# Feature-major Q and K, 2 KB bias packets, an earlier mask and new order tables in a two-layer attention kernel

### Which function is being tuned?

```python
def L0(src, mask, timestep, bias, ...):          # L3 is the same with its own weights
    emb = silu(sin_emb(timestep)) @ W_ada + b_ada
    scale, shift = split(emb[:, None, :], 2)
    x = ln(src) * (1.0 + scale) + shift
    q, k, v = (heads(x @ W + b) for W, b in ((Wq, bq), (Wk, bk), (Wv, bv)))   # (B, 16, 512, 8)
    scores = einsum('bhqd,bhkd->bhqk', q / sqrt(8), k) + bias
    probs = softmax(where(mask, -inf, scores))
    x = x + (merge(einsum('bhqk,bhkd->bhqd', probs, v)) @ Wo + bo)
    h = ln(x) * g2 + beta2
    return x + (gelu2(h @ W1 + b1) @ W2 + b2)    # gelu2(x) = x * sigmoid(1.702 x); hidden 512

def L1(x, e, ...):   # one of 8 experts for each batch element
    r = gelu(x @ Wi[e] + bi[e]) @ Wo[e] + bo[e] + x
    return ln(r) * gamma[e] + beta[e]

def L2(x, theta, phi):  # pairs of features rotated by theta and phi
```

### What was edited?

- The columns of Wq and Wk are reordered on GpSimd from (head, feature) to (feature, head) order (`wq_d`, `wk_d`), and the biases come once more in that order (`vec_d`). The scratch holds each part with its rows in that order, so the four heads of a step lie side by side: runs of 4 KB. Q needs one DMA in a step and K three, where each needed three.
- The bias tile has its query tile outside its slot, so a partition receives four pieces of 2 KB for a head, where it received one of 8 KB.
- Half of the mask goes to SyncE's queue, ahead of the first bias tiles; three of the six first bias tiles are loaded between the first stack loads. The second layer's Q, K and V weights are loaded early.
- ScalarE computes one sine early, and does the first square before the sine of the angles.
- The bias of the FFN's first layer is held over 128 rows, all but three of them zero.
- All four order tables are new. The first reciprocal root on GpSimd stands behind the copies of the first layer's weights.

```diff
 PE_ORDER = (
-    "......sssssssTsTsTTss..sTsTsTsTTs",
...
-    "ssCsTTsT...CsssTFTTTTTsTsTssTTTTTTCCCCsssTFssT",
-    "sTsTTTsTssTsTsTTsTssTsTTTCCCCsssTFssT",
...
+    "......sssssssTTTTsss..ssTTTTsssTTTTs",
...
+    "sssFT.TssTTsCs...TTTsssCCTCssFsTTTTsssTTTTTTTTCC",
+    "sssCsCsssFTTTsss.Ts.TTT.Tsss.sTTT.Ts",
...
-        hid_bias = sb("hid_bias", [PARTS, 2, F], BF16)
+        hid_bias = sb("hid_bias", [P, 2, F], BF16)
...
-        bias = sb("bias", [P, BIAS_HEADS, QT, S])
+        bias = sb("bias", [P, QT, BIAS_HEADS, S])
...
-        scratch_q = [nc.dram_tensor(f"scratch_q{b}", (2, PARTS, P, PARTS, S), BF16, kind="Internal").ap() for b in range(B)]
-        scratch_k = [nc.dram_tensor(f"scratch_k{b}", (2, P, PARTS, S), BF16, kind="Internal").ap() for b in range(B)]
+        scratch_q = [nc.dram_tensor(f"scratch_q{b}", (2, PARTS, PARTS, P, S), BF16, kind="Internal").ap() for b in range(B)]
+        scratch_k = [nc.dram_tensor(f"scratch_k{b}", (2, PARTS, P, S), BF16, kind="Internal").ap() for b in range(B)]
...
-                            sp.dma_start(scratch_q[b][l, p], qk_parts[:, p, 0:1, :].to_broadcast([P, PARTS, S])).then_inc(parts_out, 16)
+                            sp.dma_start(scratch_q[b][l, p].rearrange("j r n -> r j n"),
+                                         qk_parts[:, p, 0:1, :].to_broadcast([P, PARTS, S])).then_inc(parts_out, 16)
                         else:
-                            sp.dma_start(scratch_k[b][l, :, p, :], qk_parts[:, p, 1, :]).then_inc(parts_out, 16)
+                            sp.dma_start(scratch_k[b][l, p], qk_parts[:, p, 1, :]).then_inc(parts_out, 16)
...
-                h0 = i * G
+                h0 = (i % IB) * G
+                heads = slice(i * G, (i + 1) * G)
+                src = scratch_q[b][l].rearrange("i j (d h) n -> (i j d) h n", h=H)
+                sp.dma_start(q_stack[0:KP, heads, :], src[:, h0:h0 + G, :]).then_inc(stacks_in[i], 16)
+                src = scratch_k[b][l].rearrange("j (d h) n -> (j d) h n", h=H)
                 for p in range(PARTS):
                     rows = slice(p * PARTS * HD, (p + 1) * PARTS * HD)
-                    for stack, src in ((q_stack, scratch_q[b][l, p]), (k_stack, scratch_k[b][l])):
-                        sp.dma_start(stack[rows, h0:h0 + G, :], src.rearrange("(h d) j n -> (d j) h n", d=HD)[
-                            :, h0 - b * H:h0 - b * H + G, :]).then_inc(stacks_in[i], 16)
+                    sp.dma_start(k_stack[rows, heads, :], src[:, h0:h0 + G, :]).then_inc(stacks_in[i], 16)
...
             qkv_weights(0)
+            load_mask(sp, range(QT // 2, QT))
+            sp.dma_start(vec_d[:, :, :], a["vec"].rearrange("(h d) l v -> d h (l v)", d=HD)).then_inc(vec_in, 16)
             sp.dma_start(x[:, 1, :], a["x_t"][1]).then_inc(x_in[1], 16)
-            for head in range(BIAS_HEADS):
-                sp.dma_start(bias[:, head, :, :], bias_of(head)).then_inc(bias_in[head], 16)
+            qkv_weights(1)
             sp.dma_start(w_ada[:, 1, :], a[f"{LAYERS[1]}_cond_W_ada"]).then_inc(ada_in[1], 16)
+            for head in range(BIAS_HEADS - 3):
+                first_bias(head)
...
-            load_block(0)
+            load_stacks(0)
+            for n in range(3):
+                first_bias(BIAS_HEADS - 3 + n)
+                load_stacks(1 + n)
...
+            nc.gpsimd.memset(hid_bias[:, :, :], 0.0).then_inc(fill_done, 1)
+            for l in range(2):
+
+                pool.wait_ge(qkv_in[l], 16 * 4)
+                for dst, w in ((wq_d, wq), (wk_d, wk)):
+                    nc.gpsimd.tensor_copy(dst[:, l, :].rearrange("p (d h) -> p d h", h=H),
+                                          w[:, l, :].rearrange("p (h d) -> p d h", d=HD)).then_inc(by_feature, 1)
+                if l == 0:
+                    rsqrt(0)
...
-                pe.wait_ge(qkv_in[k // B], 16 * 4)
+                pe.wait_ge(by_feature, 2 * (k // B) + 2)
...
-                nc.tensor.matmul(bank, hid_bias[:, l, c * P:(c + 1) * P], ones_bf[0:PARTS, :], start=True, stop=False)
+                nc.tensor.matmul(bank, hid_bias[:, l, c * P:(c + 1) * P], ones_bf[:, :], start=True, stop=False)
...
-                dve.wait_ge(vec_in, 16)
+                dve.wait_ge(vec_in, 32)
```

More of the change, by code:

```diff
@@ L67 @@
 PE_ORDER = (
-    "......sssssssTsTsTTss..sTsTsTsTTs",
[L69 to L74, removed]
-    "ssCsTTsT...CsssTFTTTTTsTsTssTTTTTTCCCCsssTFssT",
-    "sTsTTTsTssTsTsTTsTssTsTTTCCCCsssTFssT",
-    "sTs.TT.sssT.sTs.sTsTsTsT.sTssTTT........CC....Css",
@@ L78 @@
[L78 to L83, removed]
+    "......sssssssTTTTsss..ssTTTTsssTTTTs",
+    "ssssTTTTsssTTTTsssCsCsTTTsTssCTTTTs",
+    "ssCsssFsTTTsCTTTTTsssCsCTTTTsssCssTTTT",
+    "sssTTTTsssFCssCTTTTsTsTTTsssCsCsTTTTs",
@@ new lines @@
+    "ssFssTTTTsssCTTTTsssCsCTTTTsssCssTTTT",
+    "sssTTTTsssFCssC.TTT.TTT.TTs.ssCssCs.sTTTT........s",
+    "ssF....TTTsTssCssCs....TTT.TTTss.TTsssC.ssCTT.TTs.",
+    "sssFT.TssTTsCs...TTTsssCCTCssFsTTTTsssTTTTTTTTCC",
+    "sssCsCsssFTTTsss.Ts.TTT.Tsss.sTTT.Ts",
+    "sss........TTT....TsssCCssCssC....TTT.TTTss.TTsssTT.TsT",
+    "ssF.sTT.TTsssC.sTTTTs...TTTsssCTCCsssFsTTTsT",
+    "ssssTTTTsssCTTTTsssCsCTTTTsssCssTTTT",
+    "sssTTTTsssFCssCTTTTsTsTTTsssCsCsTTTTs",
+    "ssFssTT.TTs.TTT.sssCsC.TsTTTTsss.CssCTT........TTs",
@@ L84 @@
+    "ssFssTTTTsssCTTTTsssCsCTTTTsssCssTTTT",
+    "sssTTTTsssFCsTTTTsssCsCTTTTsssCssTTTTFTTTTCCCCF.............",
 )
 DVE_ORDER = (
[L87 to L102, removed]
+    "............................m.....m.m.mr.m.m.m.r.m.m.mmmrmmmrm",
+    "mmmmrmmmrmmmmmrmmmrm",
+    "mmmmrnmmmrmmmmrmmmmmr",
+    "mmmrmmnmmmrmmmmrmmmrm",
+    "mnmmmrmmmrmmmmrmmmmmr",
+    "mmmrmmnmmmr..m.mmmrm.m..mr.....mn",
+    "m..m...mmrmmmmr..mm.mmr.m.mmr.m.",
+    "mmnmr.m.mm.m.r.....mmmmnrmmmmmr",
@@ L103 @@
+    "mmmmrmmnmrmmmm.rm..mmmr.m..",
+    "mmm.r.........mmmmmrmm..mmr.mmm.r.mn",
+    "mm.m.rmmm.m.rm.......mmmmrmnmmmr",
+    "mmmmrmmmrmmmmrmmmmmr",
+    "mmmrmmnmmmrmmmmrmmmrm",
+    "mnmmmrm.m.mmrm.mmmr.m..mmr.....m",
+    "mnmmmrmmmrmmmmrmmmmmr",
+    "mmmrmmnmmrmmmmrmmmmmrnn...........",
 )
 ACT_ORDER = (
[L106 to L121, removed]
+    ".............hEEEEhEEEhEEEEEhEEhEEh",
+    "EEEEhEEEEEEEEchhEEEE",
+    "EEEEhEEEEhcEEhEEEEEEh",
+    "EhEEEEEEEhcEEEEhEEEhE",
+    "EEEEhEEEEhcEEhEEEEEEh.h",
+    "EEEEEE.EEhcEEEE....hEE.hhEE",
@@ L122 @@
+    "EEE.EEEEEhcEE.EEhEEEEh..",
+    "EE..EEchEEEhEEEhEEEEEEch",
+    "EEE.hEEEE.EhEEEEh....EEEE.chh",
+    "EEE.EEEhEEEEEEh.EEEEh",
+    "EEEEh....EEEEchEEEEhEEEhE",
+    "EEEEhEEEEhcEEhEEEEEEh",
+    "EhEEEEEEEhcEEEEhEE.hEE.",
+    "EEEhEEEEEhcEE....EEhEEEhE",
+    "EEEEhEEEEhcEEhEEEEEEh",
+    "EEEEhEEEEhcEEEhEEEEEc......",
 )
@@ L129 @@
     "pppppppp",
-    "pppp.pppp",
-    "pppp.pp.pp",
+    "ppppp.ppp",
+    "ppppp.ppp.",
+    "pppppppp",
+    "pppppp.pp",
+    "pppppp.pp",
+    "pp.pppppp",
     "pppppppp",
     "pppppppp",
[L134 to L138, removed]
+    "ppppp.ppp",
     "pppppppp",
@@ L245, in build @@
         vec = sb("vec", [P, 2, NVEC])
-        wq, wk, wv = (sb(n, [P, 2, D]) for n in ("wq", "wk", "wv"))
+        vec_d = sb("vec_d", [P, 2, NVEC])
+        wv, wq_d, wk_d = (sb(n, [P, 2, D]) for n in ("wv", "wq_d", "wk_d"))
         w_ada = sb("w_ada", [P, 2, 2 * D])
@@ L286, in build @@
         ctx_tok = sb("ctx_tok", [P, QT, IB, G * HD])
+        wq, wk = (ctx_tok[:, 2 * n:2 * n + 2, :, :].rearrange("p l i n -> p l (i n)") for n in range(2))
         ctx_t, y, centred, squares = (sb(n, [P, S]) for n in ("ctx_t", "y", "centred", "squares"))
@@ L318, in build @@
         stacks_in = [sem(f"stacks_in{i}") for i in range(NI)]
-        key_rows_in, out_done = map(sem, ("key_rows_in", "out_done"))
-        fill_done, scal_f, ident_ready, ctx_clear = map(sem, ("fill_done", "scal_f", "ident_ready", "ctx_clear"))
+        key_rows_in, out_done, by_feature = map(sem, ("key_rows_in", "out_done", "by_feature"))
+        fill_done, scal_f, ident_ready, ctx_clear, table_in = map(
+            sem, ("fill_done", "scal_f", "ident_ready", "ctx_clear", "table_in"))
         scalars_ready, angle_in, angle_step, sines_ready, decay_ready, silu_step, emb_ready, ada_ready = map(
@@ L374, in bias_of, with load_mask @@
             return a["bias"][n:n + 1].rearrange("a p t k -> (a t p) k").rearrange("(p t) k -> p t k", t=QT)
+        def load_mask(queue, tiles):
+            for c in tiles:
+                rows = slice(c * P // QT, (c + 1) * P // QT)
+                for b in range(B):
+                    queue.dma_start(mask_u8[rows, b * QT:(b + 1) * QT, :],
+                                    a["mask"][:, b * QT + c, :].rearrange("(r t) s -> r t s", t=QT)).then_inc(mask_in, 16)
         block = ctx.enter_context(nc.Block())
@@ L401, in load_stacks, with load_block, first_bias @@
                 b = i // IB
-                h0 = i * G
+                h0 = (i % IB) * G
[3 more added lines that the diff above has]
```

(69 more changed lines are left out.)

### What did one profiled run look like?

One profiled execution on the slowest core, in us unless ns is written; L12 is line 12 of the kernel. 1 busy time (PEld: TensorE's weight loads), 2 busy tenths in 40 slices (PEclk: granted clock), 3 DMA queues, 4 the chain that ended last, 5 costly groups with the idle time before them and its releaser, 6 DMA issues.

```text
span 428.5 us, 6729 instructions
## 1 busy us (share of the span) xinstructions
PE 366.3 (85%) x2202; PEld 220.6 (51%) x2202; DVE 279.1 (65%) x1022; ACT 232.6 (54%) x395; POOL 147.0 (34%) x151
## 2 busy tenths in 40 slices
PE   3553589999999999995789999999298999999577
PEld 1323265745757347572647535765174638556222
DVE  2451799996969477975457846796358948781122
ACT  2240256868777366593555635676185728677211
POOL 1003346653645113623334502533135514450000
PEclk9965879999999999999797999999799999999758
DMA  6996979999956125488993503759896617640000
GB/s 182 389 354 135 228 180 296 323 367 364 320 205 226 54 101 193 164 305 326 178 346 133 198 1 102 291 174 381 210 260 265 235 52 282 234 173 0 0 0 24
DMA packets 34731, 88.38 MB, mean 206 GB/s; under 512 B 5312, under 2 KB 25350, under 8 KB 26504
## 3 DMA queue, kind: packets, MB, share of 16 engines
q10 hardware_dynamic: 9512, 61.35, 39.0%
q1 hardware_dynamic: 25184, 26.59, 23.0%
HBM read 81.03 MB, written 6.82 MB: 205 GB/s over the span
## 4 chain that ended last, share of the span: by engine, by line
PE 52%; issue 22%; DVE 10%; DMA 9%; SPq 2%; ACT 2%; ACTq 2%; POOL 1%; POOLq 0%; DVEq 0%
PE ring L811 14%; PE score L801 9%; PE ctx_acc L822 7%; DMA scratch_k<-work 5%; PE ring L713 5%; PE ring L764 3%; DMA k_stack<-scratch_k 3%; PE ring L670 2%; DVE bias L1128 2%; DVE row_max L1121 2%; PE ring L721 2%; PE ring L775 2%; PE ring L684 2%; PE ring L664 1%; PE ring L712 1%
## 5 line engine op out<-in xcount | busy, mean ns | idle before, releaser
L507 POOL TENSOR_TENSOR bias<-row_max,bias 128x512 f32<-128x512 f32 x128 | 131.9, 1048 | 199.6 <-DVE row_max L1121 199.4
L1121 DVE CUSTOM_DVE_ANT_0 bias<-score,bias 128x512 f32<-128x512 f32 x256 | 165.9, 684 | 32.8 <-issue 32.8
L600 ACT ACTIVATE probs<-ring 128x512 f32<-128x512 f32 x256 | 140.9, 602 | 64.7 <-PE ring L811 62.4
L811 PE MATMUL ring<-const,bias 128*128 128x128 f32 x1024 | 144.5, 280 | 0.6 <-ACT bias L592 0.5
L811 PEld LDWEIGHTS ring<-const,bias 128*128 128x128 f32 x1024 | 126.2, 146 | 18.9 <-issue 3.3
L801 PE MATMUL score<-k_stack,q_stack 73*128 73x512 bf16 x256 | 92.7, 400 | 25.8 <-DMA k_stack<-scratch_k 16.0
L801 PEld LDWEIGHTS score<-k_stack,q_stack 73*128 73x128 bf16 x256 | 28.1, 117 | 69.0 <-DVE row_max L1121 33.9
L822 PE MATMUL ctx_acc<-probs,v 128*9 128x512 f32 x512 | 60.7, 593 | 0.2 <-ACT probs L600 0.2
L592 ACT ACTIVATE bias<-bias,row_max 128x512 f32<-128x512 f32 x64 | 45.6, 724 | 19.8 <-DVE row_max L1121 19.4
L1128 DVE TENSOR_SCALAR bias<-bias,row_max 128x512 f32<-128x512 f32 x64 | 41.2, 644 | 0.5
L478 POOL TENSOR_TENSOR rstd<-rstd,minus_half 128x4 f32<-128x4 f32 x10 | 10.1, 1010 | 61.7 <-DVE rstd L929 61.7
(11 more groups left out here) (102 smaller groups left out, 241.5 us busy)
## 6 DMA issues: line engine op xcount, KB each, us to landing
bias<-in_bias_dram ACTq DMA_DIRECT2D x58, 1024.0 KB, 5.9
bias<-in_bias_dram SPq DMA_DIRECT2D x6, 1024.0 KB, 14.7
scratch_q<-work SPq DMA_DIRECT2D x12, 384.0 KB, 4.0
q_stack<-scratch_q SPq DMA_DIRECT2D x48, 96.0 KB
k_stack<-scratch_k SPq DMA_DIRECT2D x48, 96.0 KB
scratch_k<-work SPq DMA_DIRECT2D x12, 128.0 KB, 3.9
w<-in_L_cond_W_dram SPq DMA_DIRECT2D x4, 256.0 KB, 13.1
x<-in_x_t_dram SPq DMA_DIRECT2D x2, 256.0 KB, 5.0
```

The lines of the kernel that those rows point to most:

```text
L507: nc.gpsimd.tensor_tensor(tile, top.to_broadcast([P, S]), tile, ALU.subtract).then_inc(shift_pool, 1)
L600: nc.scalar.activation(probs_of(step, j, c), bank_of(("turn", n)), ACT.Exp, scale=-1.0).then_inc(probs_ready, 1)
L811: mm = nc.tensor.transpose(bank[:, t * P:(t + 1) * P], bias[:, head % BIAS_HEADS, t, c * P:(c + 1) * P], ident)
L1121: nc.vector.tensor_tensor_reduce(bias[:, slot, t, :], score[:, m % BANKS, :], bias[:, slot, t, :], 1.0, LOWEST, ALU.add, ALU.max, row_max[ ...
```

### What were the times without the change?

| what | value |
|---|---|
| median of three runs | 428.51 us (426.32 to 433.37) |
| profiled execution: time, span | 430.38 us, 428.5 us |
| TensorE busy | 366.3 us (85%), mean granted clock 0.92 |
| VectorE, ScalarE, GpSimd busy | 279.1 us, 232.6 us, 147.0 us |
| bias loads, ScalarE's queue | 58 of 1024 KB, median 5.9 us to landing |
| stores of Q and K parts | 12 of 384 KB and 12 of 128 KB, medians 4.0 and 3.9 us |
| stack loads | 96 of 96 KB |
| first score matmul starts | 47.3 us |

### What was expected?

TensorE was taken to bound the middle, busy 366.3 of 428.5 us. From 428.5, 18 us off for both boundaries, 2 off for the opening and 3 added for the tables gave 411.5, say 412 us, range 399 to 426.

### Faster or slower?

Change in run time: -3.0%.

The changed kernel takes 414.44 us (median of four runs, 413.35 to 417.91), against 428.91 us for the kernel before in the same comparison. The ratio is 0.970, with a 95% interval of 0.961 to 0.978: faster by 3%. The profiled execution took 413.35 us, with a span of 411.6 us where it was 428.5.

The account below looks back on a forecast made before the run.

Parts of the forecast that it names:

- first crossing: Second layer's Q and K through DRAM, first batch element: 11.64 us store, 4.53 us load; 4 to 5 and 2 to 3 off.
- each boundary: Start of the second layer's two batch elements: about 7 us each from shorter crossings, about 2 more for clock, 18 for both.
- the kept clock: TensorE's clock around the second layer's two starts, fallen to 0.86 and 0.93: about 2 us at each if not lost.
- the two weak windows of 50 us: Stretches around the second layer's two starts: TensorE busy only 42.40 and 39.91 of 50 us, clock 0.86 and 0.93.
- tables that may fit less well: New order tables: a charge of 3 us in case they fit less well than thought.
- the bias packets: Bias stream cut into 2 KB packets: stores should pass sooner, part of 4 to 5 us off a store.
- My rival to the other side: 2 KB packets slow bias, scores starve in every step, weight copies hold the opening: 436 us; slower had chance 0.08.
- the FFN bias rows: Bias rows of the FFN: said to change nothing that could be priced.
- The opening: Kernel start: the mask wait goes, GpSimd's weight copies give about 2 us back; net gain 2 us.
- The wait for the mask: Opening: 4.09 us wait for key-mask sums, as ScalarE waited 8.4 us for the mask; goes with the mask first.
- GpSimd's copies: Opening: four copies of weights ahead of the first reciprocal root, giving about 2 us back.
- Late bias slots: Late slots cost VectorE much of its 32.8 us of unexplained waits; shorter crossings and new tables should return some.

### Why was the prediction right, and which of its steps were not?

**The main cause.** The kernel is 14.5 us faster (428.9 to 414.4) mainly because TensorE no longer waits for Q and K of the second layer on their way through DRAM, and this needs both the new order tables and the new layout of the stack loads (runs of 4 KB, four loads for a step). Before, score matmuls waited 7.7 and 8.3 us for a stack load; after the change, not at all. With the new tables alone in the kernel before, the time was 427.8 us: one wait was gone, the other had grown to 12.5 us. With the old tables put back into the changed kernel, it was 427.9 us, with waits of 5.9 and 4.8 us. With the bias in 8 KB pieces, putting back either partner alone cost 12.1 us (old tables: 406.9 to 418.9) or 6.5 us (1 KB runs in six loads for a step: 407.0 to 413.5). Whether the length of the runs or the number of the loads does it was not separated.

**How the tables do it.** They act in two ways. One is cover. Between the last projection of a block's values and the first score that needs its stacks, the old tables give TensorE 12 scores, 16 groups of transposes, 5 context groups and 2 context transposes, for either batch element. By the chain of before (a score 0.22 us, a group of transposes or a context transpose 0.44, a context group 0.98) that is 15.5 us. The trace agrees: the values ended at 182.6 us and the stall began at 198.5. The new tables give the second element 24 scores, 24, 7 and 1, or 23.1 us, and no kernel with them waited there. The first element gets only 14.4 us, less than before, so cover is not what helps it.

The other way is the time at which bias loads start, which the tables also set. In the kernel before, four bias loads of 1 MB left beside the first crossing's stores, and from the issue of the last store to the first stack load it was 11.7 us. With the new tables alone in that kernel it was 6.6 us, and in the changed kernel, where one bias load left in that time, 3.5 us. The bias loads then run beside the stack loads. In 1 KB runs the issue of the 24 stack loads stretched from 10.7 us (198.47 to 209.16, in the kernel before) to 18.8 us (205.13 to 223.97, with the new tables alone). In 4 KB runs the 16 stack loads of the changed kernel left from 202.08 to 209.20 us, and TensorE did not wait. That the bias loads are what slows the stores and the 1 KB loads is read from their times in these traces; no run moved them alone.

**Total and boundaries.** I forecast 412 us, 399 to 426, and 414.4 was measured. I took 9 us off each boundary for shorter crossings and the kept clock. The waits that went were 7.7 and 8.3 us. In the two weak windows of 50 us, TensorE's busy time rose by 4.7 and 7.4 us, and the clock went to 1.00 in both. That is the right place and kind of gain, somewhat over-sized. But I gave the shortening to the layout and the 2 KB packets and charged 3 us for tables that may fit less well. The tables carry 13.5 us in the changed kernel (427.9 against 414.4), and they alone shortened the first store's part from 11.7 to 6.6 us. The tail, for which I forecast nothing, is 5.2 us shorter. In its last FFN the clock rose to 2.4 GHz in the third of four chunks, where all four ran at 1.2 before. With the new tables alone the tail was 37.2 us long, with the old ones in the changed kernel 38.0, and 42.1 before, so its gain isn't assigned to one part.

**The step that failed: the bias packets.** I counted the 2 KB packets as a gain, because stores pass between them sooner. The store's part is true but small. From the issue of the last store to the first stack load it was 3.5 us with them and 4.5 us without, 1.1 us of wait on TensorE. With the old tables it was 7.1 us with them and 12.7 without. The Trainium skill, "DMA: Bandwidth & Descriptors", section "Queues, rings and completion order", says that each DMA engine takes turns between queues packet by packet; the direction of these gaps agrees. What I missed is the other side of it. From 60 to 100 us the DMA engines are full, with SyncE's queue loading weights beside the bias. ScalarE's queue moved 7.76 MB of bias there with 2 KB packets and 9.14 with 8 KB, and a bias tile landed 18.7 to 21.3 us after its issue in place of 13.7 to 17.3 (8.6 to 10.0 in the kernel before). VectorE waited up to 4.92 us for one, and TensorE behind it was busy for 34.89 us, where it had been 38.61; its clock fell to 0.91 in that window. With 8 KB pieces in the changed kernel the time was 407.0 us. So this part of the change costs 7.5 us. Of the 7.7 us between the two traces, 3.6 us lie in the tail, where the clock differed and no bias is loaded; how much of that the packets cause isn't known.

The packets are not the whole cause of late tiles. With 8 KB pieces they still landed about 4 to 7 us later than in the kernel before, and with 8 KB pieces and the old tables TensorE was busy for only 34.45 us of the window, in a trace of that kernel's slowest execution. What else in the change slows the loads in that stage was not tried.

The issue has a price too. One bias load holds ScalarE's queue for 547 ns in place of 334, and three were held for 3.90 to 5.20 us. That is not what makes the hole: with the old tables put back into the changed kernel no issue took over 0.61 us, and VectorE waited 5.47 us for a late tile and TensorE was busy for only 33.05 us of the same window. What the held issues add was not measured apart.

My rival to the other side was that 2 KB packets slow the bias stream where the DMA engines are already full and scores starve in every step. Its mechanism came true in the crowded stage from 60 to 100 us, and not in every step: from 100 us on, TensorE was busy for over 47 of each 50 us until 350. The kernel was faster all the same, because the gain at the boundaries was larger.

**The step that was left at nothing: the FFN bias rows.** I wrote that they change nothing I can price. With three rows again the kernel took 421.0 us, 6.5 us more than 414.4. A chunk of the FFN's first layer takes 1.37 us with 3 rows and 1.08 us with 128, 4.6 us for 16 chunks, which is what the two traces differ by (4.4 us); the other 2 us of the medians are not explained. The price stood in the trace of before: the weight load of the three-row bias had 10.9 us of idle time without a visible releaser. The Trainium skill, "TensorE: Matmul & The Clock Gate", section "Step-by-step: what each phase is for", says that a weight load's time depends on its columns and not its rows. The load itself agrees (91 ns with 3 rows, 96 to 98 with 128), while the idle time in front of it does not follow the columns.

**The opening** was forecast at 2 us net, and the first score starts 3.2 us earlier (47.3 to 44.15). The wait for the mask went as forecast. GpSimd's copies cost about 0.4 us, not 2: the root's input was ready at 10.5 us and it started at 10.93.

**Late bias slots.** I hoped that VectorE's 32.8 us of waits without a releaser would shrink with the shorter crossings. They did outside the hole, from 30.4 to 17.7 us. From 60 to 100 us they grew from 2.4 to 10.9 us, and the total was 28.6 us; with 8 KB pieces it was 20.5.

Two misses lay on either side of the sum: the packets (forecast as part of a gain, a loss of 7.5 us) and the FFN bias (forecast at zero, a gain of 4.6 to 6.5). They nearly cancelled, so that the total came out this close is partly luck. What the old tables would do with 1 KB runs beside the rest of the change wasn't tried, so the share of tables and runs isn't a sum of two numbers.

### What carries over to other kernels?

When data must cross through DRAM between stages, compare two times: the work that the order gives the busiest engine between producing and needing it, and the crossing itself. Then look at what else loads at that moment. An order of instructions also decides when buffers come free and loads start, and so what the crossing has to share the DMA engines with. More cover or a faster crossing may show little in the time alone; change them together and test each with the other in place.

Cutting a stream into smaller pieces gives other queues more of the DMA engines, and that cuts both ways. Look at how long the stream's own loads take to land where the engines are full, and whether its consumer waits for them. Look at the issue times too, on the queue of an engine that also computes. When two things go wrong at one moment, look for a run that has only one of them before naming the cause.

A product with very few rows isn't cheap beside full ones: look for idle time of the weight load in front of it.

### What did the runs show of the hardware?

- The issue of a 1 MB load of 512 pieces took 547 ns; with the DMA engines full (share 1.02) single ones took up to 5.20 us in one kernel, and in another, at a share of 1.03, none over 612 ns. Of the same bytes in 128 pieces it was 334 ns and at most 377 ns (share 1.00).
- From 59 to 80 us, beside weight loads on the other queue, 1 MB loads of 512 pieces landed 18.7 to 21.3 us after their issue, and of 128 pieces 13.7 to 17.3 us, in kernels that differ in nothing else.
- On SyncE's queue an issue of a 96 KB load in 1 KB runs was held for 5.67 us, with three bias loads beside it; without them, at the same crossing in the kernel before, none of the 24 was held for more than 1.04 us. In 4 KB runs the one load of Q for a step was not held for more than 0.58 us.
- A three-row bf16 product between 128-row fp32 products made a group of three matmuls 0.29 us longer than the same product padded with zero rows to 128.
